# Softmax over two steps at once in a chunked cross-attention kernel

## The chip, the cores and the metric

The kernel runs on one core of one Trainium2 chip. The metric is the device time of one launch in microseconds (us), median of three runs.

## The reference

Attention inside chunks of 64 tokens, 8 heads of 32 channels, with q from `x` and k, v from the context (here `ctx_4096` is passed for q, k and v), an output projection, a mask, a residual and a layer norm over tokens. N = 16 batches, C = 256 channels, T = 2048 tokens, float32.

```python
scores = jnp.einsum('bnqhd,bnkhd->bnhqk', qh, kh) * scale
km = masks[:, 0, :].reshape(N, nc, CHUNK)
scores = scores + jnp.where(km[:, :, None, None, :] > 0, 0.0, NEG)
attn = jax.nn.softmax(scores, axis=-1)
out = jnp.einsum('bnhqk,bnkhd->bnqhd', attn, vh).reshape(N, T, C)
out = out @ W_out.T + b_out
out = out.transpose(0, 2, 1) * masks
...
out = _chunk_attn(ctx_4096, ...) + x
mu = jnp.mean(out, axis=2, keepdims=True)
var = jnp.mean(jnp.square(out - mu), axis=2, keepdims=True)
return (out - mu) * jax.lax.rsqrt(var + EPS)
```

## The kernel before

The work goes in 256 steps of 128 tokens, software-pipelined: at step i every engine handles parts of several steps, in a fixed order written in its `step` function. Operands are split into a high and a low fp16 half, and products take three passes. In even steps TensorE computes the scores of two steps into the two banks of `s_bank`; VectorE takes the row maximum and subtracts it, ScalarE takes the exponential, VectorE sums and inverts, and GpSimd normalises `probs`, each for one step (128x512) at a time. Three steps after its scores, TensorE transposes `probs` into the single bank `t_bank`; ScalarE copies that to `pt_hi` and VectorE subtracts to get `pt_lo`. In odd steps TensorE multiplies the transposed probabilities of two steps with v. The projections of q and k, of v and of y fill the rest of TensorE's step through three ring banks. Semaphores tie the engines, and each engine works strictly in its written order.

Of the kernel before, what the change touches and what calls it, by code (L numbers as in the profile page):

```python
# [38 lines left out]
P = 128  # L39
# [7 lines left out]
SB = T // STEP  # L47
SU = UNIT // STEP
MASKS = 5
CU = UNIT // CHUNK  # L50
QUARTER = P // 4
VS = 4
# [71 lines left out]
def build(nc, x, ctx_in, masks, w_in, b_in, w_out, b_out, out):  # L124
    es = ExitStack()
    with es:
        def sb(name, shape, dt):
            return es.enter_context(nc.sbuf_tensor(name, shape, dt))
# [26 lines left out]
        k_sb = [sb(f"k_sb{i}", [P, G, 2, UNIT], F16) for i in range(2)]  # L155
        v_sb = [sb(f"v_sb{i}", [P, 2, 2, C], F16) for i in range(VS)]
        v_whole = sb("v_whole", [P, 2, C], F32)
        row_max = [sb(f"row_max{i}", [P, 8], F32) for i in range(2)]
        row_sum = [sb(f"row_sum{i}", [P, 8], F32) for i in range(2)]
        row_inv = [sb(f"row_inv{i}", [P, 8], F32) for i in range(4)]  # L160
        probs = [sb(f"probs{i}", [P, 4 * P], F32) for i in range(4)]
        pt_hi = [sb(f"pt_hi{i}", [P, 4 * P], F16) for i in range(2)]
        pt_lo = [sb(f"pt_lo{i}", [P, 4 * P], F16) for i in range(2)]
        o_hi = [sb(f"o_hi{i}", [P, G, UNIT], F16) for i in range(2)]
# [50 lines left out]
        def scores_of(at, lag=0):  # L215
            return at.item(lag, 1, SB, STEPS)
# [81 lines left out]

            return half_of(o_bank, c)[:, (g * 2 + s) * CHUNK:(g * 2 + s + 1) * CHUNK]

        def s_rows(r):

            cols = slice(UNIT // 2 * (r % 2), UNIT // 2 * (r % 2) + UNIT // 2)
            return s_bank[:, :].rearrange("p (b x) -> p b x", b=2)[:, :, cols] \
                .rearrange("p b (a k) -> p b a k", k=CHUNK)

        def by_row(tile):

            return tile[:, :].rearrange("p (b a) -> p b a", b=2)

        def v_part(w, part):

# [91 lines left out]
        @block.gpsimd  # L404
        def _(pool):
            pool.memset(ident[:, :], 0.0).then_inc(ident_zeroed, 1)
            for tile, value in ((minus_half, -0.5), (minus_one, -1.0), (eps, EPS)):
                pool.memset(tile[:, :], value).then_inc(consts_ready, 1)
            pool.wait_ge(ident_zeroed, 1)
            pool.affine_select(out=ident[:, :], in_=ident[:, :], compare_op=ALU.not_equal, fill=1.0, base=0,  # L410
                               pattern=[[-1, P]], channel_multiplier=1).then_inc(consts_ready, 1)

            def step(at):
                y = y_of(at, 2)
                if y is not None:
                    v, g = y // G, y % G

                    wait(pool, at, y_masked, UB * G, y + 1)
                    if g == 0:
                        wait(pool, at, x_loaded[v % 2], UB // 2, v // 2 + 1, 32)  # L420
                    wait(pool, at, out_done, UB * G, y - 2 * UB * G + 1)
                    pool.tensor_tensor(z_sb[v // UB % 2][:, v % UB, g, :], y_sb[:, :], x_sb[v % 2][:, g, :], ALU.add) \  # L422
                        .then_inc(z_done, 1)

                w = v_of(at, 1)
                if w is not None:
                    wait(pool, at, v_hi_done, SB // 2, w + 1)
                    pool.tensor_tensor(v_part(w, LO), v_whole[:, :, :], v_part(w, HI), ALU.subtract).then_inc(v_lo_done, 1)  # L428
                n = rstd_of(at)
                if n is not None:  # L430

                    wait(pool, at, aggregated, 1, n + 1)
                    wait(pool, at, out_done, UB * G, n * UB * G)
                    pool.tensor_tensor(var_eps[:, :], mean_var[:, :, 1], eps[:, :], ALU.add).then_inc(rstd_chain, 1)
                    wait(pool, at, rstd_chain, 1, n + 1)
                    pool.tensor_tensor(rstd[:, :], var_eps[:, :], minus_half[:, :], ALU.pow).then_inc(rstd_done, 1)
                    wait(pool, at, rstd_done, 3, 3 * n + 1)
                    pool.tensor_tensor(shift[:, :], mean_var[:, :, 0], rstd[:, :], ALU.mult).then_inc(rstd_done, 1)
                    wait(pool, at, rstd_done, 3, 3 * n + 2)
                    pool.tensor_tensor(shift[:, :], shift[:, :], minus_one[:, :], ALU.mult).then_inc(rstd_done, 1)  # L440
                h = o_of(at, 1)
                if h is not None:
                    v, cols = h // 2, slice(256 * (h % 2), 256 * (h % 2) + 256)

                    wait(pool, at, o_hi_done, SB // 2, h + 1)
                    pool.tensor_tensor(o_lo[v % 2][:, :, cols], o_whole[h % 2][:, :, :],  # L446
                                       o_hi[v % 2][:, :, cols], ALU.subtract).then_inc(o_lo_done, 1)
                v = ctx_split_of(at, 1)
                if v is not None:

                    wait(pool, at, ctx_hi_done, UB, v + 1)
                    for ci in range(G if v else 1):
                        wait(pool, at, ctx_hi_done, UB, v + 1)
                        pool.tensor_tensor(ctx_lo[v % 2][:, ci, :], ctx_raw[v % 2][:, ci, :],  # L454
                                           ctx_hi[v % 2][:, ci, :], ALU.subtract).then_inc(ctx_lo_done, 1)
                r = scores_of(at, 1)
                if r is not None:

                    wait(pool, at, inv_done, SB, r + 1)
                    p3 = probs[r % 4][:, :].rearrange("p (a k) -> p a k", k=CHUNK)  # L460
                    inv = row_inv[r % 4][:, :].unsqueeze(2).to_broadcast([P, 8, CHUNK])
                    pool.tensor_tensor(p3, p3, inv, ALU.mult).then_inc(normed, 1)  # L462
            all_steps(pool, step)

        @block.scalar
        def _(act):
# [26 lines left out]
            def step(at):  # L493
# [28 lines left out]
                if j is not None:  # L522
# [9 lines left out]
                    else:  # L532
                        nc.scalar.activation(q_sb[v % 2][:, g, HI, :], qk_bank_of(j), ACT.Identity,
                                             bias=q_bias[:, g:g + 1]).then_inc(qk_hi_done, 1)
                r = scores_of(at)
                if r is not None:

                    wait(act, at, shifted, SB, r + 1)
                    nc.scalar.activation(probs[r % 4][:, :], probs[r % 4][:, :], ACT.Exp, scale=1.0 / Q_GAIN).then_inc(exp_done, 1)  # L539
                v = ctx_split_of(at)  # L540
                if v is not None and not first_unit(at, v):
                    split_context(at)
# [15 lines left out]
        def _(dve):  # L558
# [17 lines left out]
                              ALU.subtract).then_inc(ctx_lo_done, 1)  # L576
            split_weights(1)

            def step(at):
                j = qk_of(at, 1)  # L580
                if j is not None:
# [5 lines left out]
                    dve.scalar_tensor_tensor(out=part[v % 2][:, g, LO, :], in0=qk_bank_of(j), scalar=bias,  # L587
                                             in1=part[v % 2][:, g, HI, :], op0=ALU.add, op1=ALU.subtract) \
                       .then_inc(done, 1)
                r = scores_of(at)  # L590
                if r is not None:

                    wait(dve, at, scored, SB, r + 1)
                    dve.tensor_reduce(by_row(row_max[r % 2]), s_rows(r), AX.X, ALU.max).then_inc(max_done, 1)  # L594
                r = scores_of(at, 1)
                if r is not None:
                    p3 = probs[r % 4][:, :].rearrange("p (a k) -> p a k", k=CHUNK)

                    wait(dve, at, exp_done, SB, r + 1)
                    dve.tensor_reduce(row_sum[r % 2][:, :], p3, AX.X, ALU.add).then_inc(sum_done, 1)  # L600
                r = scores_of(at)
                if r is not None:
                    p4 = probs[r % 4][:, :].rearrange("p (b a k) -> p b a k", b=2, k=CHUNK)

                    wait(dve, at, max_done, SB, r + 1)
                    wait(dve, at, turned, SB, r - 3)
                    dve.tensor_tensor(p4, s_rows(r), by_row(row_max[r % 2]).unsqueeze(3).to_broadcast([P, 2, 4, CHUNK]),  # L607
                                      ALU.subtract).then_inc(shifted, 1)
                r = scores_of(at, 1)
                if r is not None:  # L610

                    wait(dve, at, sum_done, SB, r + 1)
                    wait(dve, at, normed, SB, r - 3)
                    dve.reciprocal(row_inv[r % 4][:, :], row_sum[r % 2][:, :]).then_inc(inv_done, 1)  # L614
                r = scores_of(at, 3)
                if r is not None:

                    wait(dve, at, pt_hi_done, SB, r + 1)
                    dve.tensor_tensor(pt_lo[r % 2][:, :], t_bank[:, :], pt_hi[r % 2][:, :], ALU.subtract) \  # L619
                       .then_inc(pt_lo_done, 1)  # L620
                y = y_of(at, 1)
                if y is not None:
                    v, g = y // G, y % G
# [41 lines left out]
        def _(pe):  # L665
# [30 lines left out]
            def step(at):  # L696
# [63 lines left out]
                if r is not None:  # L760

                    wait(pe, at, normed, SB, r + 1)
                    wait(pe, at, pt_lo_done, SB, r)
                    if r == 0:
                        pe.wait_ge(y_bias_ready, 1)
                    for k in range(4):
                        ins = nc.tensor.transpose(t_bank[:, k * P:(k + 1) * P],  # L767
                                                  probs[r % 4][:, k * P:(k + 1) * P], ident[:, :])
                    ins.then_inc(turned, 1)
                if at.i == 0:  # L770
                    pe.wait_ge(w_copied, 4)
# [83 lines left out]
```

## Time and profile before

| | |
|---|---|
| median of 3 runs | 1131.5 us (1130.06 to 1132.67) |
| profiled execution, its own time | 1130.24 us |
| its span in the profile | 1128.5 us |
| granted TensorE clock, mean | 0.991 |
| PE (TensorE matmul) busy | 1088.4 us, 96% |
| DVE (VectorE) busy | 1034.6 us, 92% |
| POOL (GpSimd) busy | 882.6 us, 78% |
| ACT (ScalarE) busy | 852.1 us, 76% |
| chain that ended last | PE 93%, DVE 3%, issue 2% |
| Exp on `probs` (ACT, L539) | 256 of 636 ns |
| normalising `probs` (POOL, L462) | 256 of 1058 ns |

The span is what the profiler saw of one execution; the time of a run is a little longer. Busy time is counted for each engine; the chain that ended last follows the work back from the last instruction, from each wait to what released it. L with a number is a line of the kernel.

### The profile page before, as it was taken

The page shows a single profiled execution, that of the slowest core. Times are in us where ns is not written, and L with a number is a line of the kernel's source. Part 1 is how long each engine was busy: PE and PEld are TensorE (multiplying, and loading weights), DVE is VectorE, ACT ScalarE, POOL GpSimd, SP SyncE. Part 2 cuts the span into 40 slices and gives each one's busy share as a digit, 9 for nine tenths or more (in the row PEclk, how much of TensorE's full clock was granted, in tenths as well). Part 3 has the DMA queues.
Part 4 walks back from the last instruction along what each step waited for, and adds up shares of the span by engine and source line. Part 5 has one row for each costly group of instructions (what it writes and reads, how often), then busy time and mean ns, then how long its engine had stood idle before and what let it go on. Part 6 is the DMA issues. An engine that isn't in the chain of part 4 may idle for free.

```text
span 1128.5 us, 67619 instructions
## 1 busy us (share of the span) xinstructions
PE 1088.4 (96%) x29976; PEld 715.3 (63%) x29976; DVE 1034.6 (92%) x1906; ACT 852.1 (76%) x1482; POOL 882.6 (78%) x840
## 2 busy tenths in 40 slices
PE   6999999999999999999999999999999999999982
PEld 4666666666666666666666666666666666666651
DVE  4999999999999999999999999999999999999983
ACT  5777687777878778687787868778687787878764
POOL 2678788778778888788788778888788788778773
PEclk9999999999999999999999999999999999999987
DMA  4222243332423324243332434324243332423224
GB/s 131 69 70 87 81 137 100 118 114 86 151 85 120 115 97 144 80 136 103 117 121 80 143 88 125 115 97 144 79 136 103 114 120 85 152 84 119 87 70 150
DMA packets 66948, 122.86 MB, mean 109 GB/s; under 512 B 8288, under 2 KB 9312, under 8 KB 66656
## 3 DMA queue, kind: packets, MB, share of 16 engines
q1 hardware_dynamic: 66656, 118.52, 33.1%
q8 instruction: 237, 3.88, 1.4%
q14 instruction: 55, 0.45, 0.1%
HBM read 84.94 MB, written 33.55 MB: 105 GB/s over the span
## 4 chain that ended last, share of the span: by engine, by line
PE 93%; DVE 3%; issue 2%; ACT 1%; DMA 1%; POOL 0%; SPq 0%; ACTq 0%; DVEq 0%; POOLq 0%
PE ring_bank L692 42%; PE ring_bank L812 15%; PE t_bank L767 13%; PE o_bank L753 10%; PE s_bank L728 9%; PE s_bank L719 4%; DVE probs L607 1%; DMA w_rows<-in_L_xattn_W_in_dram 1%; ACT w_t L550 0%; DVE pt_lo L619 0%; DVE row_max L594 0%; DVE row_sum L600 0%; POOL z_sb L422 0%; DVE q_sb L587 0%; DVE stats L641 0%
## 5 line engine op out<-in xcount | busy, mean ns | idle before, releaser
L462 POOL TENSOR_TENSOR probs<-probs,row_inv 128x512 f32<-128x512 f32 x256 | 270.7, 1058 | 110.2 <-DVE row_inv L614 110.1
L507 ACT ACTIVATE pt_hi<-t_bank 128x512 f16<-128x512 f32 x256 | 154.6, 604 | 187.6 <-PE t_bank L767 187.6
L594 DVE TENSOR_REDUCE row_max<-s_bank 128x8 f32<-128x512 f32 x256 | 175.3, 685 | 49.4 <-PE s_bank L728 47.0
L428 POOL TENSOR_TENSOR v_sb<-v_whole,v_sb 128x512 f16<-128x512 f32 x128 | 148.4, 1159 | 70.2 <-ACT v_whole L501 68.7
L422 POOL TENSOR_TENSOR z_sb<-y_sb,x_sb 128x512 f32<-128x512 f32 x128 | 163.0, 1273 | 21.1 <-DVE y_sb L631 12.6
L607 DVE TENSOR_TENSOR probs<-s_bank,row_max 128x512 f32<-128x512 f32 x256 | 174.4, 681 | 0.0
L619 DVE TENSOR_TENSOR pt_lo<-t_bank,pt_hi 128x512 f16<-128x512 f32 x256 | 166.6, 651 | 8.1 <-ACT pt_hi L507 5.9
L767 PE MATMUL t_bank<-ident,probs 128*128 128x128 f32 x1024 | 168.9, 287 | 4.7 <-DVE pt_lo L619 3.0
L600 DVE TENSOR_REDUCE row_sum<-probs 128x8 f32<-128x512 f32 x256 | 173.0, 676 | 0.0
L454 POOL TENSOR_TENSOR ctx_lo<-ctx_raw,ctx_hi 128x512 f16<-128x512 f32 x127 | 145.6, 1168 | 30.5 <-ACT ctx_hi L475 30.3
L539 ACT ACTIVATE probs<-probs 128x512 f32<-128x512 f32 x256 | 162.7, 636 | 4.4 <-DVE probs L607 3.7
L446 POOL TENSOR_TENSOR o_lo<-o_whole,o_hi 128x512 f16<-128x512 f32 x128 | 155.2, 1213 | 0.0
L692 PE MATMUL ring_bank<-ctx_hi,w_hi 128*128 128x512 f16 x512 | 153.0, 381 | 0.2 <-issue 0.2
L692 PE MATMUL ring_bank<-ctx_lo,w_hi 128*128 128x512 f16 x512 | 152.7, 380 | 0.0
L692 PE MATMUL ring_bank<-ctx_hi,w_lo 128*128 128x512 f16 x512 | 152.7, 380 | 0.0
L753 PEld LDWEIGHTS o_bank<-pt_hi,v_sb 64*32 64x32 f16 x8192 | 99.2, 90 | 60.4 <-DVE pt_lo L619 43.8
L728 PEld LDWEIGHTS s_bank<-k_sb,q_sb 32*64 32x64 f16 x12288 | 122.8, 104 | 14.9 <-issue 1.5
L753 PE MATMUL o_bank<-pt_hi,v_sb 64*32 64x64 f16 x8192 | 121.5, 195 | 4.8 <-DVE pt_lo L619 3.3
L728 PE MATMUL s_bank<-k_sb,q_sb 32*64 32x64 f16 x12288 | 123.8, 192 | 1.2 <-issue 1.1
L767 PEld LDWEIGHTS t_bank<-ident,probs 128*128 128x128 f32 x1024 | 107.8, 141 | 17.1 <-issue 5.7
L753 PE MATMUL o_bank<-pt_lo,v_sb 64*32 64x64 f16 x4096 | 116.9, 194 | 0.1
L530 ACT ACTIVATE k_sb<-ring_bank,b_in_col 128x512 f16<-128x512 f32 x128 | 88.9, 694 | 32.4 <-PE ring_bank L692 30.5
(62 smaller groups left out, 2147.8 us busy)
## 6 DMA issues: line engine op xcount, KB each, us to landing
ctx_raw<-in_ctx_dram SPq DMA_DIRECT2D x128, 256.0 KB, 3.1
x_sb<-in_x_dram SPq DMA_DIRECT2D x128, 256.0 KB, 3.1
mask<-in_mask_Bx1x_ff_dram SPq DMA_DIRECT2D x64, 256.0 KB, 3.2
out_dram<-w_rows SPq DMA_DIRECT2D x64, 256.0 KB, 2.4
out_dram<-w_t SPq DMA_DIRECT2D x64, 256.0 KB, 2.3
w_rows<-in_L_xattn_W_in_dram SPq DMA_DIRECT2D x3, 256.0 KB, 5.7
w_rows<-in_L_xattn_W_out_dram SPq DMA_DIRECT2D x1, 256.0 KB, 6.4
b_in_col<-in_L_xattn_b_in_dram SPq DMA_DIRECT2D x1, 3.0 KB, 5.1
```

The lines of the kernel that those rows point to most:

```text
L422: pool.tensor_tensor(z_sb[v // UB % 2][:, v % UB, g, :], y_sb[:, :], x_sb[v % 2][:, g, :], ALU.add) \
L462: pool.tensor_tensor(p3, p3, inv, ALU.mult).then_inc(normed, 1)
L539: nc.scalar.activation(probs[r % 4][:, :], probs[r % 4][:, :], ACT.Exp, scale=1.0 / Q_GAIN).then_inc(exp_done, 1)
L594: dve.tensor_reduce(by_row(row_max[r % 2]), s_rows(r), AX.X, ALU.max).then_inc(max_done, 1)
L600: dve.tensor_reduce(row_sum[r % 2][:, :], p3, AX.X, ALU.add).then_inc(sum_done, 1)
L607: dve.tensor_tensor(p4, s_rows(r), by_row(row_max[r % 2]).unsqueeze(3).to_broadcast([P, 2, 4, CHUNK]), ALU.subtract).then_inc(shifted, 1)
L619: dve.tensor_tensor(pt_lo[r % 2][:, :], t_bank[:, :], pt_hi[r % 2][:, :], ALU.subtract) \
L692: ins = nc.tensor.matmul(dst, w[:, w_block(matrix, co, ci), :], a[:, ci, :], start=k == 0 and ci == 0, stop=k == 2 and ci == G - 1)
L728: ins = nc.tensor.matmul(dst[:, c // 2, g, c % 2, :], q_sb[v % 2][rows, g, a, chunk], k_sb[v % 2][rows, g, b, chunk], start=False, stop=k ...
L753: ins = nc.tensor.matmul(o_tile(c, g, r % 2)[head, :], v_sb[w % VS][rows, r % 2, part, P * g + head.start:P * g + head.stop], pt[r % 2][ro ...
L767: ins = nc.tensor.transpose(t_bank[:, k * P:(k + 1) * P], probs[r % 4][:, k * P:(k + 1) * P], ident[:, :])
L812: ins = nc.tensor.matmul(dst.rearrange("p (a c) -> p a c", a=G), c[v % 2][:, ci, t0:t0 + P], wv, start=k == 0 and ci == 0, stop=k == 2 and ...
```

## The change

The maximum, the subtraction, the exponential, the sum, the reciprocal and the normalisation each run once for a pair of steps, on 128x1024 instead of 128x512; semaphores then rise by 2. The tiles `row_max`, `row_sum` and `row_inv` get 16 columns, `row_inv` has two buffers instead of four, and `probs` has three buffers of two steps instead of four of one. The layout of a pair in `probs` is that of the two scores banks. The pair's maximum and subtraction lie in VectorE's even step and the exponential in ScalarE's; the sum and reciprocal in VectorE's odd step, the normalisation in GpSimd's odd step. VectorE's subtraction for `pt_lo` comes between the maximum and the subtraction in even steps, and after the reciprocal in odd ones. TensorE's work and order are unchanged.

```diff
--- before.py
+++ after.py
@@ -47,6 +47,7 @@
 SB = T // STEP
 SU = UNIT // STEP
 MASKS = 5
+PAIRS = 3
 CU = UNIT // CHUNK
 QUARTER = P // 4
 VS = 4
@@ -155,10 +156,10 @@
         k_sb = [sb(f"k_sb{i}", [P, G, 2, UNIT], F16) for i in range(2)]
         v_sb = [sb(f"v_sb{i}", [P, 2, 2, C], F16) for i in range(VS)]
         v_whole = sb("v_whole", [P, 2, C], F32)
-        row_max = [sb(f"row_max{i}", [P, 8], F32) for i in range(2)]
-        row_sum = [sb(f"row_sum{i}", [P, 8], F32) for i in range(2)]
-        row_inv = [sb(f"row_inv{i}", [P, 8], F32) for i in range(4)]
-        probs = [sb(f"probs{i}", [P, 4 * P], F32) for i in range(4)]
+        row_max = [sb(f"row_max{i}", [P, 16], F32) for i in range(2)]
+        row_sum = [sb(f"row_sum{i}", [P, 16], F32) for i in range(2)]
+        row_inv = [sb(f"row_inv{i}", [P, 16], F32) for i in range(2)]
+        probs = [sb(f"probs{i}", [P, 8 * P], F32) for i in range(PAIRS)]
         pt_hi = [sb(f"pt_hi{i}", [P, 4 * P], F16) for i in range(2)]
         pt_lo = [sb(f"pt_lo{i}", [P, 4 * P], F16) for i in range(2)]
         o_hi = [sb(f"o_hi{i}", [P, G, UNIT], F16) for i in range(2)]
@@ -298,15 +299,23 @@
 
             return half_of(o_bank, c)[:, (g * 2 + s) * CHUNK:(g * 2 + s + 1) * CHUNK]
 
-        def s_rows(r):
-
-            cols = slice(UNIT // 2 * (r % 2), UNIT // 2 * (r % 2) + UNIT // 2)
-            return s_bank[:, :].rearrange("p (b x) -> p b x", b=2)[:, :, cols] \
-                .rearrange("p b (a k) -> p b a k", k=CHUNK)
-
         def by_row(tile):
 
-            return tile[:, :].rearrange("p (b a) -> p b a", b=2)
+            return tile[:, :].rearrange("p (a k) -> p a k", k=CHUNK)
+
+        def pair_of(at, lag=0):
+
+            r = scores_of(at, lag)
+            return None if r is None or r % 2 else r
+
+        def probs_of(r):
+
+            return probs[r // 2 % PAIRS]
+
+        def probs_block(r, k):
+
+            first = k // G * UNIT + r % 2 * (UNIT // 2) + k % G * P
+            return probs_of(r)[:, first:first + P]
 
         def v_part(w, part):
 
@@ -453,13 +462,12 @@
                         wait(pool, at, ctx_hi_done, UB, v + 1)
                         pool.tensor_tensor(ctx_lo[v % 2][:, ci, :], ctx_raw[v % 2][:, ci, :],
                                            ctx_hi[v % 2][:, ci, :], ALU.subtract).then_inc(ctx_lo_done, 1)
-                r = scores_of(at, 1)
+                r = pair_of(at, 1)
                 if r is not None:
 
-                    wait(pool, at, inv_done, SB, r + 1)
-                    p3 = probs[r % 4][:, :].rearrange("p (a k) -> p a k", k=CHUNK)
-                    inv = row_inv[r % 4][:, :].unsqueeze(2).to_broadcast([P, 8, CHUNK])
-                    pool.tensor_tensor(p3, p3, inv, ALU.mult).then_inc(normed, 1)
+                    wait(pool, at, inv_done, SB, r + 2)
+                    inv = row_inv[r // 2 % 2][:, :].unsqueeze(2).to_broadcast([P, 16, CHUNK])
+                    pool.tensor_tensor(by_row(probs_of(r)), by_row(probs_of(r)), inv, ALU.mult).then_inc(normed, 2)
             all_steps(pool, step)
 
         @block.scalar
@@ -532,11 +540,12 @@
                     else:
                         nc.scalar.activation(q_sb[v % 2][:, g, HI, :], qk_bank_of(j), ACT.Identity,
                                              bias=q_bias[:, g:g + 1]).then_inc(qk_hi_done, 1)
-                r = scores_of(at)
+                r = pair_of(at)
                 if r is not None:
 
-                    wait(act, at, shifted, SB, r + 1)
-                    nc.scalar.activation(probs[r % 4][:, :], probs[r % 4][:, :], ACT.Exp, scale=1.0 / Q_GAIN).then_inc(exp_done, 1)
+                    wait(act, at, shifted, SB, r + 2)
+                    nc.scalar.activation(probs_of(r)[:, :], probs_of(r)[:, :], ACT.Exp, scale=1.0 / Q_GAIN) \
+                        .then_inc(exp_done, 2)
                 v = ctx_split_of(at)
                 if v is not None and not first_unit(at, v):
                     split_context(at)
@@ -576,6 +585,14 @@
                               ALU.subtract).then_inc(ctx_lo_done, 1)
             split_weights(1)
 
+            def split_probs(at):
+                r = scores_of(at, 3)
+                if r is not None:
+
+                    wait(dve, at, pt_hi_done, SB, r + 1)
+                    dve.tensor_tensor(pt_lo[r % 2][:, :], t_bank[:, :], pt_hi[r % 2][:, :], ALU.subtract) \
+                       .then_inc(pt_lo_done, 1)
+
             def step(at):
                 j = qk_of(at, 1)
                 if j is not None:
@@ -587,37 +604,31 @@
                     dve.scalar_tensor_tensor(out=part[v % 2][:, g, LO, :], in0=qk_bank_of(j), scalar=bias,
                                              in1=part[v % 2][:, g, HI, :], op0=ALU.add, op1=ALU.subtract) \
                        .then_inc(done, 1)
-                r = scores_of(at)
+                r = pair_of(at)
                 if r is not None:
 
-                    wait(dve, at, scored, SB, r + 1)
-                    dve.tensor_reduce(by_row(row_max[r % 2]), s_rows(r), AX.X, ALU.max).then_inc(max_done, 1)
-                r = scores_of(at, 1)
+                    wait(dve, at, scored, SB, r + 2)
+                    dve.tensor_reduce(row_max[r // 2 % 2][:, :], by_row(s_bank), AX.X, ALU.max).then_inc(max_done, 2)
+                if at.i % 2 == 0:
+                    split_probs(at)
                 if r is not None:
-                    p3 = probs[r % 4][:, :].rearrange("p (a k) -> p a k", k=CHUNK)
-
-                    wait(dve, at, exp_done, SB, r + 1)
-                    dve.tensor_reduce(row_sum[r % 2][:, :], p3, AX.X, ALU.add).then_inc(sum_done, 1)
-                r = scores_of(at)
+
+                    wait(dve, at, max_done, SB, r + 2)
+                    wait(dve, at, turned, SB, r - 2 * PAIRS + 2)
+                    dve.tensor_tensor(by_row(probs_of(r)), by_row(s_bank),
+                                      row_max[r // 2 % 2][:, :].unsqueeze(2).to_broadcast([P, 16, CHUNK]),
+                                      ALU.subtract).then_inc(shifted, 2)
+                r = pair_of(at, 1)
                 if r is not None:
-                    p4 = probs[r % 4][:, :].rearrange("p (b a k) -> p b a k", b=2, k=CHUNK)
-
-                    wait(dve, at, max_done, SB, r + 1)
-                    wait(dve, at, turned, SB, r - 3)
-                    dve.tensor_tensor(p4, s_rows(r), by_row(row_max[r % 2]).unsqueeze(3).to_broadcast([P, 2, 4, CHUNK]),
-                                      ALU.subtract).then_inc(shifted, 1)
-                r = scores_of(at, 1)
-                if r is not None:
-
-                    wait(dve, at, sum_done, SB, r + 1)
-                    wait(dve, at, normed, SB, r - 3)
-                    dve.reciprocal(row_inv[r % 4][:, :], row_sum[r % 2][:, :]).then_inc(inv_done, 1)
-                r = scores_of(at, 3)
-                if r is not None:
-
-                    wait(dve, at, pt_hi_done, SB, r + 1)
-                    dve.tensor_tensor(pt_lo[r % 2][:, :], t_bank[:, :], pt_hi[r % 2][:, :], ALU.subtract) \
-                       .then_inc(pt_lo_done, 1)
+
+                    wait(dve, at, exp_done, SB, r + 2)
+                    dve.tensor_reduce(row_sum[r // 2 % 2][:, :], by_row(probs_of(r)), AX.X, ALU.add).then_inc(sum_done, 2)
+
+                    wait(dve, at, sum_done, SB, r + 2)
+                    wait(dve, at, normed, SB, r - 2)
+                    dve.reciprocal(row_inv[r // 2 % 2][:, :], row_sum[r // 2 % 2][:, :]).then_inc(inv_done, 2)
+                if at.i % 2:
+                    split_probs(at)
                 y = y_of(at, 1)
                 if y is not None:
                     v, g = y // G, y % G
@@ -765,7 +776,7 @@
                         pe.wait_ge(y_bias_ready, 1)
                     for k in range(4):
                         ins = nc.tensor.transpose(t_bank[:, k * P:(k + 1) * P],
-                                                  probs[r % 4][:, k * P:(k + 1) * P], ident[:, :])
+                                                  probs_block(r, k), ident[:, :])
                     ins.then_inc(turned, 1)
                 if at.i == 0:
                     pe.wait_ge(w_copied, 4)
```

## Rows read from the trace of the kernel before

**Rows 1.** Windows view: span; busy PE, PEld, DVE, ACT, POOL; clock, DMA, GB/s.
```profile
60.00:1050.00 990.00, 986.10 (x27448) 650.38 (x27436) 939.02 (x1725) 768.21 (x1340) 804.44 (x757) 1.00 0.35 110
```

**Rows 2.** TensorE's waits: total us, times, longest us.
```profile
PE o_bank L753 <- DVE pt_lo L619: 3.3, 6, 1.1
PE t_bank L767 <- DVE pt_lo L619: 3.0, 2, 1.5
PE s_bank L719 <- DVE probs L607: 1.6, 4, 0.7
```

**Rows 3.** VectorE's timeline within an even step: start us, duration us.
```profile
501.04 0.68 DVE L600 TENSOR_REDUCE row_sum<-probs 128x8 f32<-128x512 f32 x1
501.63 0.68 DVE L607 TENSOR_TENSOR probs<-s_bank,row_max 128x512 f32<-128x512 f32 x1
502.22 0.19 DVE L614 RECIPROCAL row_inv<-row_sum 128x8 f32<-128x8 f32 x1
502.33 0.64 DVE L619 TENSOR_TENSOR pt_lo<-t_bank,pt_hi 128x512 f16<-128x512 f32 x1
```

## Prediction

> TensorE bounds the kernel where the change acts. From 60 to 1050 us it is busy 986.1 of 990 us at full clock, so at most 3.9 us can be won in the steady part [rows 1]. The change leaves every matmul and transpose as it is; it only alters what VectorE, ScalarE and GpSimd do between scores and transposes.
>
> VectorE starts of neighbouring 512-wide instructions lie about 0.59 us apart, of the 8-wide reciprocal 0.11 us. A width of 1024 should therefore take about 1.08 us, an estimate from these rows, so each of maximum, subtraction and sum saves about 0.1 us a pair, the reciprocal 0.11 us: 0.4 us a pair, near 53 us of VectorE's time over 128 pairs [rows 3]. VectorE (939 us busy in the same stretch) is nearly full but not the limit, so this shows up as idle time [rows 1].
>
> What can reach the end are TensorE's own waits on softmax work: 3.3 + 3.0 + 1.6 = 7.9 us, mainly in the fill and the drain, where VectorE limits [rows 2]. Earlier release of the scores banks should remove the 1.6 us; the pair's longer latency gives some of the rest back. I take a gain of about 1 us: 1131.5 - 1 = 1130.5 us.
>
> The strongest way to the other side: the pair's subtraction ends about 0.9 us later after the scores (1.08 + 0.56 + 1.08 against 3 x 0.59), the doubled Exp later still, and ScalarE, working in order, then delays pt_hi and so pt_lo, for which the attention matmuls wait; 0.1 us in each of 128 pairs would give 1144 us [rows 3].
>
> I predict 1130.5 us, range 1126 to 1140; chances: faster 0.30, within 0.2% 0.44, slower 0.26.

## The result and the profile after

The changed kernel takes 1143.71 us (median, 1142.22 to 1146.65) against 1130.78 us for the kernel before in the same comparison: ratio 1.0123, 95% interval 1.0086 to 1.016. It is slower by 12.9 us. The profiled execution took 1142.45 us, its span is 1140.7 us, longer by 12.2 us.

The windows view of the kernel after, same stretch and columns as [rows 1]:

```profile
60.00:1050.00 990.00, 979.78 (x27135) 641.86 (x27121) 925.01 (x1243) 747.04 (x1211) 772.70 (x635) 1.00 0.34 109
```

TensorE had 3.9 us idle here and now has 10.2, and in the same 990 us it gets through 1.1% fewer recorded matmuls (27135 for 27448). The granted clock is the same. VectorE's busy time went down by 14 us; about 11 us of that (an estimate, 1.1% of 939) go with the smaller amount of work.

TensorE's waits after (total us, times, longest us), to be held against [rows 2]:

```profile
PE ring_bank L823 <- DVE q_sb L604: 8.9, 21, 0.6
...
PE t_bank L778 <- DVE pt_lo L593: 6.7, 3, 3.4
PE o_bank L764 <- DVE pt_lo L593: 1.8, 4, 0.6
...
PE t_bank L778 <- POOL probs L470: 1.4, 1, 1.4
```

The wait of the scores for the subtraction is gone, as forecast. But a wait stands at the top that the kernel before did not have: the v projection (L823) waits, 21 times, until VectorE has emptied a ring bank by writing the low half of q (L604). From the seventh pair of steps to the 125th these are TensorE's only waits of more than 0.15 us for another engine: 20 waits, 8.5 of 10.1 us. The rest is "issue", time in which it waits for nothing that the profile shows.

Where in the run the 12.2 us lie can be read from the starts of the scores' mask matmuls in TensorE's timeline, one per pair of steps. Undisturbed pairs take 8.40 us in both kernels. The seventh pair starts at 67.79 us before and 67.98 after (+0.2). Over the 119 pairs from there, what exceeds 8.397 us a pair adds up to 6.9 us before and 17.4 after (+10.5). From the start of the pair after those to the end of the span it is 54.5 and 56.1 us (+1.6). The steady excess sits in two of the eight pairs of each batch: the second (1.2 us in all before, 10.6 after) and the eighth (0.2 before, 4.0 after). The other six have less than before (5.5 us in all before, 2.8 after).

One such pair after, in VectorE's timeline (start us, duration us; the scores' mask matmuls of this pair start at 365.65), answering to [rows 3]:

```profile
363.80 1.22 DVE L625 TENSOR_REDUCE row_sum<-probs 128x16 f32<-128x1024 f32 x1 [0.59 <-ACT probs L547]
...
367.73 1.21 DVE L611 TENSOR_REDUCE row_max<-s_bank 128x16 f32<-128x1024 f32 x1
369.57 0.69 DVE L593 TENSOR_TENSOR pt_lo<-t_bank,pt_hi 128x512 f16<-128x512 f32 x1 [0.63 <-ACT pt_hi L515]
370.18 1.21 DVE L618 TENSOR_TENSOR probs<-s_bank,row_max 128x1024 f32<-128x1024 f32 x1
371.31 1.35 DVE L670 TENSOR_SCALAR masked<-mask 128x512 bf16<-128x512 f32 x1
372.59 0.74 DVE L604 SCALAR_TENSOR_TENSOR q_sb<-ring_bank,q_bias,q_sb 128x512 f16<-128x512 f32 x1
373.25 1.20 DVE L625 TENSOR_REDUCE row_sum<-probs 128x16 f32<-128x1024 f32 x1
374.54 0.25 DVE L629 RECIPROCAL row_inv<-row_sum 128x16 f32<-128x16 f32 x1
374.71 0.63 DVE L593 TENSOR_TENSOR pt_lo<-t_bank,pt_hi 128x512 f16<-128x512 f32 x1
```

and TensorE's line at its end:

```profile
373.39 0.39 PE L823 MATMUL ring_bank<-w_hi,ctx_hi 128*128 128x256 f16 x2 [0.58 <-DVE q_sb L604]
```

VectorE stands still for 0.63 us because `pt_hi` is not there, with the subtraction behind it in its order; then `masked` takes 1.35 us; so `q_sb` is written from 372.59 on and TensorE can go on only at 373.39. (`masked` is the mask in bfloat16, for the mask matmuls.) This pair took 9.15 us (365.65 to 374.80) instead of 8.40.

In the kernel before, the same pair (its mask matmuls start at 364.45) read, on VectorE and on TensorE:

```profile
365.71 0.69 DVE L594 TENSOR_REDUCE row_max<-s_bank 128x8 f32<-128x512 f32 x1 [0.53 <-PE s_bank L728]
...
368.50 0.74 DVE L587 SCALAR_TENSOR_TENSOR q_sb<-ring_bank,q_bias,q_sb 128x512 f16<-128x512 f32 x1
```

```profile
371.44 0.38 PE L812 MATMUL ring_bank<-w_hi,ctx_hi 128*128 128x256 f16 x2
```

VectorE now comes to the maximum later, without a pause of its own there: its pause lay ahead of the maximum and now lies ahead of the sum, which waits for the pair's Exp (total us, times, longest us; first before, then after):

```profile
DVE row_max L594 <- PE s_bank L728: 47.0, 88, 1.5
```

```profile
DVE row_sum L625 <- ACT probs L547: 39.8, 66, 1.3
...
DVE row_max L611 <- PE s_bank L739: 4.1, 11, 1.4
```

Why `pt_hi` is late is in ScalarE's timeline of the kernel after, from the Exp of the pair before on:

```profile
362.64 1.06 ACT L547 ACTIVATE probs<-probs 128x1024 f32<-128x1024 f32 x1 [1.60 <-DVE probs L618]
363.61 1.04 ACT L483 ACTIVATE ctx_hi<-ctx_raw 128x1024 f16<-128x1024 f32 x1
364.55 0.58 ACT L515 ACTIVATE pt_hi<-t_bank 128x512 f16<-128x512 f32 x1
...
365.98 0.70 ACT L541 ACTIVATE q_sb<-ring_bank,q_bias 128x512 f16<-128x512 f32 x1
366.55 1.53 ACT L559 ACTIVATE w_t<-z_sb,shift,rstd 128x512 f32<-128x512 f32 x2
367.97 0.60 ACT L507 ACTIVATE v_sb<-ring_bank 128x512 f16<-128x512 f32 x1
...
368.92 0.62 ACT L515 ACTIVATE pt_hi<-t_bank 128x512 f16<-128x512 f32 x1
...
371.49 1.06 ACT L547 ACTIVATE probs<-probs 128x1024 f32<-128x1024 f32 x1 [1.37 <-DVE probs L618]
```

(`w_t` is the normalised output, written ahead of its store; the text below calls these instructions the stores' activations.) And of the kernel before, the same pair:

```profile
359.75 0.62 ACT L539 ACTIVATE probs<-probs 128x512 f32<-128x512 f32 x1
360.27 1.05 ACT L475 ACTIVATE ctx_hi<-ctx_raw 128x1024 f16<-128x1024 f32 x1
...
361.95 0.60 ACT L507 ACTIVATE pt_hi<-t_bank 128x512 f16<-128x512 f32 x1 [0.64 <-PE t_bank L767]
...
364.49 1.53 ACT L550 ACTIVATE w_t<-z_sb,shift,rstd 128x512 f32<-128x512 f32 x2
...
366.86 0.63 ACT L507 ACTIVATE pt_hi<-t_bank 128x512 f16<-128x512 f32 x1
...
368.15 0.62 ACT L539 ACTIVATE probs<-probs 128x512 f32<-128x512 f32 x1
```

Against the start of the mask matmuls, the second `pt_hi` starts at +2.41 us before and +3.27 us after, the Exp behind it at +3.70 and +5.84. Between the first `pt_hi` and the second ScalarE has no pause in either kernel, so lateness of the first goes through to the second (less the 0.5 us of the Exp that stood between them before). Before the change a pause stood ahead of the first (0.64 us); after it the pause stands ahead of the Exp (1.60 us), with the context split and `pt_hi` behind. The waits of ScalarE over the run (total us, times, longest us) tell the same, first before, then after:

```profile
ACT pt_hi L507 <- PE t_bank L767: 187.6, 196, 3.3
...
ACT probs L539 <- DVE probs L607: 3.7, 4, 1.6
```

```profile
ACT probs L547 <- DVE probs L618: 158.8, 127, 3.0
...
ACT pt_hi L515 <- PE t_bank L778: 37.6, 66, 3.6
```

Its spare time used to lie ahead of `pt_hi`, where it let ScalarE catch up. Now it lies ahead of the Exp, and is used up before the work that `pt_hi` must follow.

### The profile page after: what moved, and what is told of

Read it like the earlier page. It is cut to its first block and busy times, and to the rows that moved or that the text cites. A ratio compares the mean times of both kernels' runs of the same rounds, so it can differ in the third digit from the quotient of the medians.

```text
span 1140.7 us, 67115 instructions
## 1 busy us (share of the span) xinstructions
PE 1092.1 (96%) x29976; PEld 712.9 (62%) x29976; DVE 1028.5 (90%) x1394; ACT 837.8 (73%) x1354; POOL 855.9 (75%) x712
## 5 line engine op out<-in xcount | busy, mean ns | idle before, releaser
L470 POOL TENSOR_TENSOR probs<-probs,row_inv 128x1024 f32<-128x1024 f32 x128 | 243.6, 1903 | 127.8 <-DVE row_inv L629 124.9
L547 ACT ACTIVATE probs<-probs 128x1024 f32<-128x1024 f32 x128 | 135.3, 1057 | 158.8 <-DVE probs L618 158.8
L625 DVE TENSOR_REDUCE row_sum<-probs 128x16 f32<-128x1024 f32 x128 | 155.2, 1213 | 40.0 <-ACT probs L547 39.8
L593 DVE TENSOR_TENSOR pt_lo<-t_bank,pt_hi 128x512 f16<-128x512 f32 x256 | 167.9, 656 | 21.7 <-ACT pt_hi L515 21.3
L515 ACT ACTIVATE pt_hi<-t_bank 128x512 f16<-128x512 f32 x256 | 152.9, 597 | 38.6 <-PE t_bank L778 37.6
L611 DVE TENSOR_REDUCE row_max<-s_bank 128x16 f32<-128x1024 f32 x128 | 155.4, 1214 | 4.5 <-PE s_bank L739 4.1
L618 DVE TENSOR_TENSOR probs<-s_bank,row_max 128x1024 f32<-128x1024 f32 x128 | 155.3, 1213 | 0.2
```

The lines of the kernel that those rows point to most:

```text
L470: pool.tensor_tensor(by_row(probs_of(r)), by_row(probs_of(r)), inv, ALU.mult).then_inc(normed, 2)
L515: nc.scalar.activation(pt_hi[r % 2][:, :], t_bank[:, :], ACT.Copy).then_inc(pt_hi_done, 1)
L611: dve.tensor_reduce(row_max[r // 2 % 2][:, :], by_row(s_bank), AX.X, ALU.max).then_inc(max_done, 2)
L618: dve.tensor_tensor(by_row(probs_of(r)), by_row(s_bank), row_max[r // 2 % 2][:, :].unsqueeze(2).to_broadcast([P, 16, CHUNK]), ALU.subtract ...
L625: dve.tensor_reduce(row_sum[r // 2 % 2][:, :], by_row(probs_of(r)), AX.X, ALU.add).then_inc(sum_done, 2)
```

## The experiments

Theory A: ScalarE's order. The pair's Exp starts and ends late, what follows it in order (ctx_hi, the stores' activations, v_sb) pushes `pt_hi`, VectorE waits. (The context split is `ctx_hi`, the high half of the context.) Theory B, the rival: `masked` on VectorE, which takes 1.35 us here and 0.42 us in the same pair before, stands in front of `q_sb`. And the change has two halves, doubled instructions and the new place of `pt_lo`; either might carry the loss.

### Changed kernel, context split ahead of the Exp

```diff
+                v = ctx_split_of(at)
+                if v is not None and not first_unit(at, v):
+                    split_context(at)
                 r = pair_of(at)
                 if r is not None:
                     wait(act, at, shifted, SB, r + 2)
...
-                v = ctx_split_of(at)
-                if v is not None and not first_unit(at, v):
-                    split_context(at)
```

> The changed kernel with one move: ScalarE splits the context (ctx_hi, 1.04 us, every second even step) before the pair's Exp, in the time in which it waits for the subtraction, instead of behind it. Theory A (ScalarE's order): the Exp over a pair ends late, pushes ctx_hi, the stores' activations, v_sb and pt_hi behind it, VectorE waits 0.63 us for pt_hi, and q_sb comes too late for the v matmuls. Then TensorE's waits for q_sb fall from 8.9 to under 3 us, the pairs of 9.16 us go back to 8.4, and the time to 1132 to 1136 us. Theory B (VectorE's masked, 1.35 us instead of 0.42 while GpSimd works, stands in front of q_sb): the waits stay near 8 us and the time at 1141 to 1144 us.

Measured: 1132.92 us, ratio to the kernel before 1.001 (0.9995 to 1.0026). The wait for `q_sb` is gone from TensorE's list. ScalarE's timeline, one pair:

```profile
359.18 1.05 ACT L483 ACTIVATE ctx_hi<-ctx_raw 128x1024 f16<-128x1024 f32 x1
360.12 1.05 ACT L550 ACTIVATE probs<-probs 128x1024 f32<-128x1024 f32 x1
361.38 0.60 ACT L515 ACTIVATE pt_hi<-t_bank 128x512 f16<-128x512 f32 x1 [0.21 <-PE t_bank L778]
...
363.39 1.53 ACT L559 ACTIVATE w_t<-z_sb,shift,rstd 128x512 f32<-128x512 f32 x2
...
365.76 0.63 ACT L515 ACTIVATE pt_hi<-t_bank 128x512 f16<-128x512 f32 x1
```

ctx_hi fills the time in which ScalarE waited for the subtraction. The second `pt_hi` starts 1.88 us after the mask matmuls (at 363.88), earlier than before the change. VectorE's waits for `pt_hi` fall from 21.3 us in all to 5.4, and two of its groups (x, busy us, mean ns) read:

```profile
L593 DVE TENSOR_TENSOR pt_lo<-t_bank,pt_hi 128x512 f16<-128x512 f32 x256 | 168.5, 658 | 6.0 <-ACT pt_hi L515 5.4
...
L670 DVE TENSOR_SCALAR masked<-mask 128x512 bf16<-128x512 f32 x64 | 34.1, 533 | 0.0
```

The excess of the second pairs of a batch falls from 10.6 to 2.4 us, of the eighth from 4.0 to 0.5. `masked` was not touched and yet went from 1092 to 533 ns on average: its length is partly a consequence of where the other engines stand. That the context itself is split sooner is not what helps: TensorE waited for neither of its halves in the steady part of the changed kernel. Theory A holds; 10.8 of the 12.9 us are back, and the time cannot be told from that of the kernel before.

### Changed kernel, masked moved out of the way of q_sb

```diff
...
                        .then_inc(done, 1)
+                v = masked_of(at)
+                if v is not None:
+                    wait(dve, at, mask_loaded[v % MASKS], 0, v // MASKS + 1, 16)
+                    wait(dve, at, scored, SB, (v - 1) * SU)
+                    dve.tensor_scalar(masked[v % 2][:, :], mask[v % MASKS][:, :], 0.0, 0.0, ALU.is_gt, ALU.is_equal) \
+                       .then_inc(masked_done, 1)
                 r = pair_of(at)
...
         def masked_of(at):
-            return at.item(-2, 4, UB, UNITS)
+            return at.item(-1, 4, UB, UNITS)
...
```

The same lines go from the end of VectorE's step.

> The changed kernel with one move: VectorE writes masked in the odd step after its low half of k or q, where it waits for the Exp anyway, instead of at the end of the even step in front of it. Theory B: the waits for q_sb vanish (under 1 us) and the time is 1131 to 1135 us. Theory A: pt_hi is as late as before, so VectorE still waits 0.6 us for it in one pair of eight, and the waits for q_sb stay at 4 us or more, the time at 1138 us or more. If lateness of pt_hi and masked add up against one slack of about 1 us, both this run and the one with the context first clear most of the waits.

Measured: 1140.29 us, ratio 1.0099 (1.0075 to 1.0123). The waits for `q_sb` vanish here too, but only 3.4 us come back, and the two intervals overlap (1.0086 to 1.016 for the changed kernel). VectorE's group:

```profile
L593 DVE TENSOR_TENSOR pt_lo<-t_bank,pt_hi 128x512 f16<-128x512 f32 x256 | 168.1, 657 | 21.0 <-ACT pt_hi L515 20.7
```

`pt_hi` is as late as without the move, and the lateness comes out elsewhere, as TensorE's timeline shows:

```profile
272.64 0.59 PE L702 MATMUL ring_bank<-o_hi,w_hi 128*128 128x512 f16 x2 [0.28 <-DVE k_sb L604]
...
284.18 0.21 PE L763 MATMUL o_bank<-pt_lo,v_sb 64*32 64x64 f16 x4 [0.54 <-issue]
...
908.38 0.21 PE L763 MATMUL o_bank<-pt_hi,v_sb 64*32 64x64 f16 x3 [1.40 <-issue]
```

The y projection waits for `k_sb` (four times, 1.0 us in all), and in the steady part the intervals from the start of the attention matmuls to the transposes exceed their usual length by 7.5 us in all (1.2 in the changed kernel). Much of that is put down to "issue", so how late `pt_hi` costs time here is not shown. Both theories missed half: B named a link of the chain rightly, but taking that link away leaves most of the loss; A's forecast of the time (1138 us or more) held, its forecast of the wait that would remain (`q_sb`) did not.

### Changed kernel, low half of P back behind the subtraction

```diff
-                if at.i % 2 == 0:
-                    split_probs(at)
...
-                if at.i % 2:
-                    split_probs(at)
+                split_probs(at)
```

> The changed kernel with its second half undone: the low half of P behind the pair's subtraction and the pair's sum and reciprocal's place, in even steps too, so that only the doubled instructions are left. If the low half's new place is what delays the subtraction, the time falls to about 1132 us. If the place is needed because the doubled instructions before it are too long, the attention matmuls wait for pt_lo in every pair, by 0.3 to 1 us, and the time is 1165 to 1260 us.

Measured: 1153.5 us, ratio 1.0203 (1.0188 to 1.0218). TensorE's first wait:

```profile
PE o_bank L761 <- DVE pt_lo L593: 20.1, 44, 1.8
```

The attention matmuls wait for `pt_lo`, though in a third of the pairs and not in all, so the time stays below the 1165 us expected. With the doubled instructions the new place of `pt_lo` is needed: without it they lose more.

### Kernel before, low half of P moved alone

```diff
...
                     dve.tensor_reduce(by_row(row_max[r % 2]), s_rows(r), AX.X, ALU.max).then_inc(max_done, 1)
+                if at.i % 2 == 0:
+                    split_probs(at)
...
-                r = scores_of(at, 3)
-                if r is not None:
...
+                if at.i % 2:
+                    split_probs(at)
```

> The kernel before with only the second half of the change: single-step instructions, the low half of P between maximum and sum in even steps. If the doubled instructions are the cause, the time stays within 0.3% of 1131 us and TensorE has no repeated wait for q_sb; if the new place of the low half is the cause, the time is 1138 to 1144 us with waits for q_sb or for the subtraction.

Measured: 1135.49 us, ratio 1.0045 (1.003 to 1.006): a small loss, somewhat over the 0.3% expected, and no repeated wait for `q_sb`. VectorE's first wait shows what the move costs it:

```profile
DVE pt_lo L584 <- ACT pt_hi L507: 70.2, 99, 1.4
```

VectorE (5.9 us before) reaches `pt_lo` ahead of `pt_hi` in most even steps, with the subtraction queued behind. So ScalarE's pause moves in this kernel as well (187.6 us ahead of `pt_hi` and 3.7 ahead of the Exp before):

```profile
ACT probs L539 <- DVE probs L617: 120.6, 141, 2.2
ACT pt_hi L507 <- PE t_bank L773: 75.8, 113, 2.0
```

The moved pause alone does not cost 12.9 us, then. In the second pairs of a batch the low half of q is here written from 5.80 us after the mask matmuls on (median), against 4.06 in the kernel before and 6.94 in the changed one: late, but in time for the v projection. On TensorE the idle time that the profile shows in the steady part is mostly "issue"; how the move leads to 0.45% stays open.

### Control: kernel before, context split ahead of the Exp

```diff
+                v = ctx_split_of(at)
+                if v is not None and not first_unit(at, v):
+                    split_context(at)
                 r = scores_of(at)
                 if r is not None:
                     wait(act, at, shifted, SB, r + 1)
...
-                v = ctx_split_of(at)
-                if v is not None and not first_unit(at, v):
-                    split_context(at)
```

> Control: the kernel before, with single-step instructions, and only ScalarE's split of the context moved ahead of the Exp of the same step. If that move undoes a wait that the change had brought in (theory A), there is nothing to undo here: the time stays within 0.3% of 1131 us. If the move is a gain of its own that hid a loss of another origin, the time falls by the same 10 us or so, to 1119 to 1124 us.

Measured: 1131.37 us against 1128.76 us of the kernel before in this comparison, ratio 1.002 (1.0008 to 1.0032). The move that gives 10.8 us in the changed kernel gives nothing in the kernel before, and costs 0.2%. It is no gain of its own; it undoes what the change brought in.

## Why the prediction was wrong

The forecast was 1130.5 us, a gain of 1 us; measured were 1143.71 us, a loss of 12.9 us.

The main cause: the subtraction, and with it the Exp, now covers a pair, has the low half of P in front of it, and ends later. ScalarE works strictly in its written order, so it waits for the subtraction in front of the Exp (158.8 us over the run, in 127 of 128 pairs; 3.7 us before the change) and has lost most of the pause in front of `pt_hi` (37.6 us left of 187.6). In two of eight pairs ScalarE has both the context split (the context's high half) and the activations that write the normalised output to do ahead of `pt_hi`. There `pt_hi` comes 0.5 to 0.9 us later (medians), VectorE waits for it with the subtraction queued behind, writes the low half of q late, and the v projection on TensorE waits for its ring bank: 21 waits, 20 of them in these pairs, 8.9 us in all, that were not there before. The profiled span grew by 12.2 us, 10.5 of them in the steady part. Putting only the context split ahead of the Exp, into ScalarE's new pause, took the changed kernel from 1143.71 to 1132.92 us; the same move in the unchanged kernel gave nothing (1131.37 against 1128.76 us).

- That TensorE bounds the kernel was right, and the conclusion was right as far as it went: 3.9 us of idle time in 990 us left nothing to win. It says nothing on how much there is to lose. The other engines run 76 to 92% busy, in a fixed order and with few buffers, so a late result of theirs can make TensorE wait.
- The saving on VectorE was mis-sized: 0.4 us a pair forecast, next to nothing measured. A 1024-wide instruction was estimated at 1.08 us from start to start; the timeline after gives 1.13. And the reciprocal used to come one instruction behind the sum, with the subtraction between them; now it stands right behind the sum and waits for it, 1.29 to 1.31 us from start to start. Added up for a pair: before, six times 0.59 and twice 0.11, so 3.76 us; after, 1.13 + 1.13 + 1.31 + 0.17 = 3.74 us.
- The wait of the scores for the subtraction (1.6 us before) did vanish. The fill and drain (the first and last pairs) gave nothing: the drain costs 1.6 us more. In the last pair VectorE waits twice 1.25 us for an Exp over a pair, and the transposes wait for `pt_lo` up to 3.4 us.
- The failed step: the sum held nothing for late results but about 0.6 us (1.6 us won with the scores banks less a latency that leaves a gain of 1 us), because TensorE showed hardly any wait and slack was taken for granted. The runs showed 10.5 us in the steady part in its place. The way there was written down, and given a small share: the pair's subtraction ends 0.9 us later, ScalarE delays `pt_hi`, and the attention matmuls wait 0.1 us for `pt_lo` in each of 128 pairs, 1144 us. That chain was right as far as `pt_hi`. Its 0.9 us was mis-sized: in the pair shown the Exp, which waits for the subtraction, started 2.1 us later after the mask matmuls (5.84 against 3.70 us), since VectorE also came late to the maximum and waited for `pt_hi`. Its end was another: the v projection, by 0.2 to 0.6 us in most of two pairs of eight. That 1144 us lies so close to the measured time is luck.
- Slack was never measured, though the trace of the kernel before had it: in the pair shown, the low half of q was done at 369.24 us and the v projection that needs its bank began at 371.44, so 2.2 us. Counted from the pair's mask matmuls, that write started at 4.05 us before and at 6.94 after, 2.9 us later. Of these, 0.8 us are the later start of the maximum (VectorE had waited 0.59 us for the Exp of the pair before), 0.4 us the instructions from there to `masked` with the doubled ones among them, 0.7 us the pause for `pt_hi`, and 0.95 us the longer `masked` (1.28 against 0.33 us to the next start). 2.9 less 2.2 is the 0.7 us by which such a pair is longer.
- `masked` (the mask in bfloat16, which VectorE writes ahead of the low half of q) is a link in the chain and not the cause. Moving it behind `q_sb` cleared the waits for `q_sb` as well, but the kernel still took 1140.29 us. `pt_hi` stayed late there (VectorE waited 20.7 us for it); by what path that reaches TensorE in that kernel is open, since most of its gaps are put down to nothing that the trace shows. With the context split moved, `masked` went from 1092 to 533 ns untouched.
- The low half of P between maximum and subtraction is what makes the doubled instructions bearable: with it put back the kernel took 1153.5 us, the attention matmuls waiting 20.1 us for it. Alone, with single-step instructions, it cost 0.45% (1135.49 us), though ScalarE's pause moved there too (120.6 us ahead of the Exp, 75.8 ahead of `pt_hi`). So the moved pause by itself is not enough; the 12.9 us come only with the doubled instructions. By what path the 0.45% come is open.

## What to carry to other kernels

Where the bounding engine is nearly full, merging instructions on its helpers cannot win much, and it makes each result come later: look at which engine waits in its written order for the merged result, and what stands behind it there. An in-order engine's pause is worth having just ahead of the result that others need; if a change moves the pause, move independent work into the new one. Before giving a saving per merged instruction, read start-to-start distances, and see whether a dependent instruction has lost the one that stood between.

## What the runs showed of the hardware

`masked` (VectorE, tensor_scalar, float32 to bfloat16, both in SBUF) takes 0.41 to 1.36 us with the same shapes in the changed kernel. GpSimd's timeline beside the long one above, which ran from 371.31 to 372.66 us:

```profile
370.11 1.16 POOL L437 TENSOR_TENSOR v_sb<-v_whole,v_sb 128x512 f16<-128x512 f32 x1
371.22 1.17 POOL L455 TENSOR_TENSOR o_lo<-o_whole,o_hi 128x512 f16<-128x512 f32 x1
```

It ends some 0.3 us after GpSimd's instruction does (372.39). In the kernel before, the same `masked` started at 368.17 us and took 0.42 us, and GpSimd's `o_lo`, which started 0.02 us later, took 1.42 us instead of 1.17:

```profile
368.17 0.42 DVE L659 TENSOR_SCALAR masked<-mask 128x512 bf16<-128x512 f32 x1
```

```profile
368.19 1.42 POOL L446 TENSOR_TENSOR o_lo<-o_whole,o_hi 128x512 f16<-128x512 f32 x1
```

In these rows the one that starts first runs at its usual length and the other ends later. The Trainium skill, page "SBUF — State Buffer", sections "SBUF: two separate sides" and "Who interferes with whom", states that VectorE and GpSimd share one pair of SBUF ports under an exclusive lock held for a whole instruction, and that tensor_scalar is among the operations that can take it; these rows agree with it.
